# Transformer layer with NF4 weights on one core: the NF4 lookup as a chain of eight parametric-relu activations on ScalarE inside the FFN

### Which function is being tuned?

```python
NF4_CODE = [-1.0, -0.6961928, -0.5250731, ..., 0.7229568, 1.0]   # 16 values

def attn(x, wq, wk, wv, wo):
    q, k, v = heads(x @ wq.T), heads(x @ wk.T), heads(x @ wv.T)  # 32, 8, 8 heads of 128
    s = einsum('bhgnd,bhmd->bhgnm', q, k) / sqrt(128)
    s = where((j <= i) & (i - j < 64), s, -inf)
    return merge(softmax(s) @ v) @ wo.T

def dequant_nf4(q, absmax, shape):
    return (NF4_CODE[q.reshape(-1)].reshape(-1, 64) * absmax[:, None]).reshape(shape)

def ffn(x, gate_q, gate_absmax, up_q, up_absmax, down_q, down_absmax):
    Wg, Wu = dequant(gate), dequant(up)        # (1792, 512) each
    Wd = dequant(down)                         # (512, 1792)
    return (silu(x @ Wg.T) * (x @ Wu.T)) @ Wd.T

x = x + attn(layernorm(x), ...)
x = x + ffn(layernorm(x), ...)
```

### What does the change do?

The eight-line lookup on GpSimd and DVE, its buffers and the DRAM copy of the weights go. Codes are loaded straight into the buffer of the raw weights, and ScalarE turns a code into its NF4 value in place by eight dependent activations of 128x1024, each a parametric relu of a scaled and shifted input; DVE then multiplies by the scales, once for each of gate, up and down. In the FFN this is done for the next pair, three activations behind each of the eight Silus of this pair. The first pair is looked up within three steps of the attention, two activations behind each query copy. Its weights are split in the last attention iteration. All hardware loops over steps and pairs, on every engine, become unrolled code, and GpSimd's rounding of the hidden values gets a second, neutral operation.

```diff
-        w_ffn = nc.dram_tensor("w_ffn_dram", (MT, P, 3 * D), F32).ap()
...
+NF_OPS = 8
+NF_KNOTS = [
+    (0.07958031445741653, -0.5420195460319519, 1.1777211427688599),
+    (-1.0, 0.14906363189220428, 1.070391297340393),
...
+    (1.0, 0.3122097849845886, 2.5508170127868652),
+]
+NF_ZERO = 0.78175288438797
...
@@ sync: loads
+            def load_codes(p, raw, kinds):
+                for m in kinds:
+                    sp.dma_start(raw[:, :, m, :].bitcast(I32),
+                                 codes[2 * p:2 * p + 2, :, D * m:D * m + D].rearrange("t p d -> p t d")
+                                 ).then_inc(sem(f"codes{m}_loaded"), 16)
+            def load_absmax(p, am):
+                for t in range(2):
+                    for half in range(2):
+                        sp.dma_start(am[64 * half:64 * half + 64, t, :, :].rearrange("p m d -> p (m d)"),
+                                     absmax[2 * p + t:2 * p + t + 1, half, :].broadcast_to([64, 3 * D])
+                                     ).then_inc(sem("absmax_loaded"), 16)
...
-            with sp.Fori(0, N_KV - 2) as i:
-                iteration(i, 1, group(i, 1), group(i, 2), True)
+            iteration(None, 0, 0, 1)
+            load_codes(0, nf_raw0, range(3))
+            load_absmax(0, nf_am0)
+            for i in range(N_KV - 2):
+                iteration(i, 1, group(i, 1), group(i, 2))
...
-            for i in range(PAIRS):
-                if i:
-                    sp.wait_ge(sem("gateup_split"), i * 4)
-                    sp.wait_ge(sem("down_split"), i * 2)
-                sp.dma_start(wf_raw, w_ffn[2 * i:2 * i + 2].rearrange(
-                    "t p (m d) -> p t m d", m=3)).then_inc(sem("wf_loaded"), 16)
+            load_codes(1, wf_raw, range(3))
+            sp.wait_ge(sem("out_ready"), 4 * STEPS)
+            load_absmax(1, nf_am)
+            for p in range(2, PAIRS):
+                sp.wait_ge(sem("gateup_split"), 4 * p)
+                load_codes(p, wf_raw, range(2))
+                sp.wait_ge(sem("nf_dequantised"), 3 * p)
+                load_absmax(p, nf_am)
+                sp.wait_ge(sem("down_split"), 2 * p)
+                load_codes(p, wf_raw, (2,))
...
@@ gpsimd: nf_lines is gone
-            def iteration(i, it, nf, next_nf, last=False):
+            def iteration(i, it, last=False):
                 c = 2 * it
-                for m in range(1, NF_PER_STEP) if nf else ():
-                    nf_lines(i, it, m)
                 for j in range(BANKS):
                     normalise(i, c, j)
-                if nf:
-                    nf_lines(i, it, NF_PER_STEP)
                 split_wo(i, it)
-                for m in range(NF_PER_STEP + 1, NF_CHUNKS) if nf else ():
-                    nf_lines(i, it, m)
                 if not last:
                     split_qkv(i, it + 1, 0, 2)
+                else:
+                    pool.wait_ge(sem("nf_dequantised"), 3)
+                    split_wf(None, 0, nf_raw0, (0, 1), "gateup")
...
+                if last:
+                    split_wf(None, 0, nf_raw0, (2,), "down")
...
@@ gpsimd: round_h
-                                       1.0, None, ALU.mult).then_inc(sem("h_rounded"), 1)
+                                       1.0, 0.0, ALU.mult, ALU.add).then_inc(sem("h_rounded"), 1)
...
@@ scalar
+            def nf_chain(i, p, m, raw, k0, k1):
+                at = raw[:, :, m, :]
+                for k in range(k0, k1):
+                    scale, bias, alpha = NF_KNOTS[k]
+                    if k == 0:
+                        act.wait_ge(sem(f"codes{m}_loaded"), of_pair(i, p, 16, 16))
+                    else:
+                        act.wait_ge(sem("nf_step"), of_pair(i, p, 3 * NF_OPS, NF_OPS * m + k))
+                    act.activation(at, at if k else at.bitcast(I32), ACT.Prelu, bias=bias, scale=scale, alpha=alpha
+                                   ).then_inc(sem("nf_step"), 1)
+            def nf_first(m):
+                return {f"query{h}": [(lambda k: nf_chain(None, 0, m, nf_raw0, k, k + 2), 2 * h)]
+                        for h in range(GROUP)}
...
+            step(None, 2 * N_KV + 1, extra=nf_first(0))
...
+            step(None, STEPS - 4, extra=nf_first(1))
+            step(None, STEPS - 3, extra=nf_first(2))
...
+            def nf_next(i, p, n):
+                m, k = divmod(3 * n, NF_OPS)
+                nf_chain(i, p, m, wf_raw, k, min(k + 3, NF_OPS))
+                if k + 3 > NF_OPS:
+                    nf_chain(i, p, m + 1, wf_raw, 0, k + 3 - NF_OPS)
...
-            with act.Fori(0, PAIRS - 1) as i:
+            for i in range(PAIRS - 2):
                 for n in range(8):
                     silu(i, 1, n)
+                    nf_next(i, 2, n)
...
@@ vector: nf_least and nf_combine are gone
+            def nf_scale(i, p, m, raw, am):
+                at = raw[:, :, m, :]
+                dve.wait_ge(sem("nf_step"), of_pair(i, p, 3 * NF_OPS, NF_OPS * m + NF_OPS))
+                dve.wait_ge(sem("absmax_loaded"), of_pair(i, p, 64, 64))
+                dve.scalar_tensor_tensor(at, at, -NF_ZERO, am[:, :, m, :], ALU.add, ALU.mult
+                                         ).then_inc(sem("nf_dequantised"), 1)
...
+            def pair(i, p, ahead):
                 for n in range(8):
+                    inner(i, p, n)
                     if n:
+                        inner_lo(i, p, n - 1)
+                    if ahead and n in (3, 6):
+                        nf_scale(i, p + 1, n // 3 - 1, wf_raw, nf_am)
+                down(i, p, 0, 1)
+                inner_lo(i, p, 7)
+                down(i, p, 1, 3)
+                if ahead:
+                    nf_scale(i, p + 1, 2, wf_raw, nf_am)
+                down(i, p, 3, TILES)
...
@@ tensor: only the loops
-            with pe.Fori(0, N_KV - 2) as i:
+            for i in range(N_KV - 2):
                 step(i, 2)
                 step(i, 3)
```

More of the change, by code:

```diff
@@ L58 @@
 WO_COLS = GROUP * D
[L63 to L71, removed]
+NF_KNOTS = [
+    (0.07958031445741653, -0.5420195460319519, 1.1777211427688599),
+    (-1.0, 0.14906363189220428, 1.070391297340393),
+    (1.0, 0.16525204479694366, 1.2067636251449585),
+    (1.0, 0.21009011566638947, 1.5598063468933105),
+    (-1.0, 0.7546035647392273, 1.178746223449707),
+    (-1.0, 1.0483671426773071, 2.4557044506073),
+    (-1.0, 1.272669792175293, 1.5489296913146973),
+    (1.0, 0.3122097849845886, 2.5508170127868652),
 ]
+NF_ZERO = 0.78175288438797
 def times(i, c, per, off):
@@ L115, in build @@
         with ExitStack() as nf4:
-            nf_q = sb(nf4, "nf_q", [P, 2, CH], I32)
-            nf_am = sb(nf4, "nf_am", [P, 2, CH])
-            nf_line = sb(nf4, "nf_line", [P, 2, 8, CH])
+            nf_raw0 = sb(nf4, "nf_raw0", [P, 2, 3, D])
+            nf_am0 = sb(nf4, "nf_am0", [P, 2, 3, D])
+        wf_lo = sb(ctx, "wf_lo", [P, 2, 3, D], F32R)
         wf_hi = sb(ctx, "wf_hi", [P, 2, 3, D], F32R)
-        wf_lo = sb(ctx, "wf_lo", [P, 2, 3, D], F32R)
         with ExitStack() as att:
@@ L157, in build @@
             h_full = sb(ffn, "h_full", [P, 2, STEP])
+            nf_am = sb(ffn, "nf_am", [P, 2, 3, D])
         def bank_pair(name):
@@ L191, in load_wo @@
                 sp.dma_start(w_raw[:, 0:WO_COLS], w_o[g]).then_inc(sem("raw_loaded"), 16)
[L193 to L219, removed]
-                if nf:
-                    nf_load(i, it, 0)
-                    if i is not None or it:
-                        nf_store(i, it - 1, NF_CHUNKS - 1)
-                load_wo(i, it, g)
[L225 to L230, removed]
+            def load_codes(p, raw, kinds):
[3 more added lines that the diff above has]
+                                 ).then_inc(sem(f"codes{m}_loaded"), 16)
@@ new lines, in load_absmax, with iteration @@
+            def load_absmax(p, am):
[4 more added lines that the diff above has]
+                                     ).then_inc(sem("absmax_loaded"), 16)
+            def iteration(i, it, g, next_g):
+                load_wo(i, it, g)
+                if next_g is not None:
@@ L239, in _ @@
             load_x(8, 16)
-            iteration(None, 0, 0, 1, True)
-            with sp.Fori(0, N_KV - 2) as i:
-                iteration(i, 1, group(i, 1), group(i, 2), True)
[L243 to L253, removed]
-            sp.wait_ge(sem("wo_split"), 4 * ITS)
-            for i in range(PAIRS):
-                if i:
-                    sp.wait_ge(sem("gateup_split"), i * 4)
-                    sp.wait_ge(sem("down_split"), i * 2)
-                sp.dma_start(wf_raw, w_ffn[2 * i:2 * i + 2].rearrange(
-                    "t p (m d) -> p t m d", m=3)).then_inc(sem("wf_loaded"), 16)
+            iteration(None, 0, 0, 1)
[3 more added lines that the diff above has]
+                iteration(i, 1, group(i, 1), group(i, 2))
+            iteration(None, N_KV - 1, N_KV - 1, 0)
+            for i in range(N_KV - 1):
+                iteration(i, N_KV, group(i, 0), group(i, 1))
+            iteration(None, ITS - 1, N_KV - 1, None)
```

(160 more changed lines are left out.)

### What did one profiled run look like?

One profiled execution on the slowest core, in us unless ns is written; L12 is line 12 of the kernel. 1 busy time (PEld: TensorE's weight loads), 2 busy tenths in 40 slices (PEclk: granted clock), 3 DMA queues, 4 the chain that ended last, 5 costly groups with the idle time before them and its releaser, 6 DMA issues.

```text
span 1782.7 us, 26807 instructions
## 1 busy us (share of the span) xinstructions
PE 1689.3 (95%) x8452; PEld 1421.4 (80%) x8452; DVE 1065.1 (60%) x1959; ACT 545.3 (31%) x1624; POOL 979.2 (55%) x1442
## 2 busy tenths in 40 slices
PE   8798999899899979898999989899999999999999
PEld 7677878787787868687877878788888888888887
DVE  6767777677777676776667766744564233233233
ACT  3333433333343434333334433334431100100100
POOL 6667576666667673767566676623333343343341
PEclk8899999999999999999999999999999999999999
DMA  5212221322212221213222222211110010010002
GB/s 186 81 63 73 71 82 52 104 80 75 72 63 74 68 96 31 91 53 104 75 81 72 64 69 71 84 52 41 47 36 1 36 36 0 35 35 0 35 0 94
DMA packets 57999, 110.72 MB, mean 62 GB/s; under 512 B 7392, under 2 KB 41696, under 8 KB 53856
## 3 DMA queue, kind: packets, MB, share of 16 engines
q1 hardware_dynamic: 48736, 94.40, 15.7%
q10 hardware_dynamic: 9216, 15.73, 3.5%
HBM read 79.17 MB, written 15.20 MB: 53 GB/s over the span
## 4 chain that ended last, share of the span: by engine, by line
PE 62%; DVE 12%; POOL 10%; DMA 7%; issue 6%; SPq 2%; ACT 1%; POOLq 0%; DVEq 0%; ACTq 0%
PE ps_r L934 27%; PE ps_o L934 11%; PE ps_p L934 9%; PE ps_s L934 9%; DMA w_raw<-w_qkv_dram 5%; PE ps_s L1033 4%; POOL qkv_lo L321 3%; PE ps_p L1051 2%; POOL probs L370 2%; DMA nf_am<-absmax_dram 2%; POOL qkv_hi L317 2%; POOL nf_line L355 2%; DVE nf_line L672 2%; DVE nf_line L680 1%; DVE nf_line L671 1%
## 5 line engine op out<-in xcount | busy, mean ns | idle before, releaser
L934 PE MATMUL ps_r<-xnT_hi,qkv_hi 128*128 128x512 f32 x768 | 305.5, 398 | 2.7 <-DVE xnT_lo L644 1.4
L934 PE MATMUL ps_r<-xnT_lo,qkv_hi 128*128 128x512 f32 x768 | 301.5, 393 | 0.0
L934 PE MATMUL ps_r<-xnT_hi,qkv_lo 128*128 128x512 f32 x768 | 300.8, 392 | 0.0
L370 POOL TENSOR_TENSOR probs<-probs,rsum 128x512 f32<-128x512 f32 x128 | 135.2, 1058 | 254.9 <-DVE rsum L727 254.8
L523 ACT ACTIVATE probs<-masked_s,negmax 128x128 f32<-128x128 f32 x512 | 198.9, 391 | 201.0 <-DVE negmax L719 200.9
L934 PE MATMUL ps_r<-wo_hi,oT_hi 128*128 128x512 f32 x512 | 215.1, 420 | 0.2 <-DVE resid L792 0.2
L426 POOL TENSOR_SCALAR hT_hi<-h_full 128x512 fp32r<-128x512 f32 x56 | 95.2, 1699 | 215.2 <-DVE h_full L876 215.2
L1033 PE MATMUL ps_s<-kT,qT 128*128 128x128 f32 x1024 | 150.3, 304 | 59.8 <-DVE masked_s L711 55.0
L934 PE MATMUL ps_r<-wo_lo,oT_hi 128*128 128x512 f32 x512 | 204.6, 400 | 0.0
L934 PE MATMUL ps_r<-wo_hi,oT_lo 128*128 128x512 f32 x512 | 203.7, 398 | 0.0
L1033 PEld LDWEIGHTS ps_s<-kT,qT 128*128 128x128 f32 x1024 | 142.8, 213 | 72.7 <-DVE masked_s L711 63.7
(11 more groups left out here) (96 smaller groups left out, 3722.0 us busy)
## 6 DMA issues: line engine op xcount, KB each, us to landing
w_raw<-w_qkv_dram SPq DMA_DIRECT2D x15, 1536.0 KB, 8.9
w_raw<-w_o_dram SPq DMA_DIRECT2D x16, 1024.0 KB, 4.9
vshift<-vtile ACTq DMA_DIRECT2D x48, 256.0 KB, 3.8
nf_q<-codes_dram SPq DMA_DIRECT2D x84, 128.0 KB, 2.3
nf_am<-absmax_dram SPq DMA_DIRECT2D x168, 64.0 KB, 2.8
w_ffn_dram<-nf_line SPq DMA_DIRECT2D x84, 128.0 KB, 1.7
w_raw<-w_ffn_dram SPq DMA_DIRECT2D x7, 1536.0 KB, 6.2
out_dram<-resid SPq DMA_DIRECT2D x16, 256.0 KB, 2.0
```

The source lines that it names most:

```text
L370: pool.tensor_tensor(p, p, rsum[:, j, :, None].broadcast_to([P, 4, P]), ALU.mult).then_inc(sem("normalised"), 1)
L934: last = pe.matmul(ps, s, m, start=(a == 0), stop=(a == n - 1))
```

### How long did it take before?

| | before |
|---|---|
| time, median of 3 (lowest to highest) | 1779.22 us (1779.1 to 1780.46) |
| the profiled execution, first to last instruction | 1782.7 us |
| TensorE (PE) busy | 1689.3 us (95%) |
| VectorE (DVE) busy | 1065.1 us (60%) |
| GpSimd (POOL) busy | 979.2 us (55%) |
| ScalarE (ACT) busy | 545.3 us (31%) |
| mean granted TensorE clock | 0.974 |

### What happened to the run time?

Change in run time: -6.0%.

| | before | after |
|---|---|---|
| time, median | 1779.16 us (1778.96 to 1780.46) | 1672.34 us (1671.26 to 1672.98) |
| the profiled execution, first to last instruction | 1782.7 us | 1669.5 us |
| mean granted TensorE clock | 0.974 | 0.999 |

The ratio is 0.940 (0.9386 to 0.9413): the kernel is 106.8 us faster.

What follows compares the result with a forecast made beforehand. TensorE was taken to bound the attention wherever its operands are ready, and to be nearly never idle in the FFN. About 100 us gained in the attention less 9 us given back led to 1688 us, range 1668 to 1722 us.

Steps and rivals of the forecast that it cites:

- The mechanism: Attention: the lookup's minima and maxima stand ahead of the masking in DVE's in-order queue; TensorE waits 54.4 us for masked scores.
- The price of the attention: Attention, 60 to 1160 us: matmuls 0.204 us apart with the lookup should run at 0.185 us, gaining about 100 us.
- The sum of the forecast: Whole kernel: about 100 us gained in the attention, 9 us given back, giving 1688 us.
- The 9 us for the chain: Three attention steps with eight activations each between query copies, and settling the first FFN pair's order: 9 us given back.
- room for the chain: FFN: three chain steps and a Silu take about 4.2 us and fit into the 5.5 us between two Silus.
- The rival for a slower kernel: FFN: two table loads per slot and 1.6 us chain steps add 120 us, ending about 1808 us; chance of slower 0.06.
- unrolling matters little: All engines' loops: unrolling costs or gives little, since TensorE's named waits are not at loop ends; no size given.

### Why was the prediction right?

**The cause.** The kernel gained 106.8 us (1779.16 to 1672.34 us) because the NF4 lookup left the instruction queues of DVE and GpSimd in the attention; on ScalarE, mostly in the FFN, it is free. With the lookup left out altogether the kernel before took 1673.4 us, no more than 1.1 us from the changed kernel. With its loops unrolled and the lookup in place it took 1782.0 us, beside 1780.2 us without unrolling. With the change made but the loops kept, and scaled copies in place of the parametric relus, it took 1672.1 us. So the whole gain is that the lookup no longer stands in those two queues during the attention. How much of it belongs to the other engine and how much to the other stage is not shown: no run put the old lookup into the FFN, or the whole chain of activations into the attention.

**The mechanism, said to be the lookup's instructions ahead of the masking in DVE's queue, was right, but it had two sides.** A lookup chunk holds DVE's queue for its eight instructions and for the wait until GpSimd's lines are there; scores that TensorE has finished are masked behind it. The runs that shortened one side or the other fall in one order by that holding time (DVE's lookup instructions plus DVE's wait for lines, in sum):

| kernel | lookup instructions + wait for lines on DVE | time |
|---|---|---|
| before | 400 + 161 = 561 us | 1779 us |
| lookup's loads and stores left out | 433 + 88 = 521 us | 1750 us |
| GpSimd's lines on 8 columns | 347 + 75 = 422 us | 1712 us |
| DVE's lookup on 8 columns | 186 + 140 = 326 us | 1689 us |
| no lookup | 0 | 1673 us |

The three partial gains, 30, 66 and 91 us, add up to more than the whole 107 us: the two sides meet in one wait, and shortening either of them takes nearly all of it away. TensorE's wait for the masking falls from 55 us to 6.4 us with short DVE instructions and to 2.2 us with short GpSimd lines.

The holding time is not the whole account, though. The kernel with short GpSimd lines waits least for the masking and is still 23 us slower than the one with short DVE instructions. It waits for the normalised probabilities instead, 32.8 us against 15.3 us (17.0 us in the kernel before). GpSimd makes them in its own queue, behind the lookup's lines and the split of the next weights, and there it stood 171.8 us for the lookup's scales and 54.8 us for those weights to be loaded (116.5 and 13.5 us before). That these waits delay the probabilities is likely from the order of the queue; no run shows it by itself.

One wait of the kernel before, in the order of the timeline (start, duration, what ended the idle time):

```profile
637.28 0.40 POOL L349 TENSOR_SCALAR nf_line<-nf_q 128x256 f32<-128x256 int32 x1 [4.09 <-DMA nf_am<-absmax_dram]
...
640.10 0.39 PE L934 MATMUL ps_r<-wo_hi,oT_lo 128*128 128x512 f32 x1
641.29 0.87 POOL L363 TENSOR_SCALAR nf_line<-nf_line 128x256 f32<-128x256 f32 x2 [0.19 <-POOL nf_line L355]
642.20 0.42 DVE L670 SCALAR_TENSOR_TENSOR nf_line<-nf_line 128x256 f32<-128x256 f32 x1 [5.83 <-POOL nf_line L363]
...
642.54 0.83 DVE L671 TENSOR_TENSOR nf_line<-nf_line 128x256 f32<-128x256 f32 x1
643.18 1.31 POOL L321 TENSOR_TENSOR qkv_lo<-w_raw,qkv_hi 128x512 fp32r<-128x512 f32 x1
643.29 1.48 DVE L672 SCALAR_TENSOR_TENSOR nf_line<-nf_line 128x256 f32<-128x256 f32 x1
...
644.69 0.82 DVE L673 TENSOR_TENSOR nf_line<-nf_line 128x256 f32<-128x256 f32 x1
...
645.44 0.68 DVE L711 TENSOR_TENSOR masked_s<-ps_s,mask 128x512 f32<-128x512 f32 x1
...
646.17 3.78 PE L1033 MATMUL ps_s<-kT,qT 128*128 128x128 f32 x16 [5.68 <-DVE masked_s L711]
```

TensorE is out of work at 640.5 us. GpSimd has waited 4.09 us for the load of the chunk's scales, and DVE stands 5.83 us for GpSimd's lines. DVE then does four lookup instructions, three of them stretched from 0.42 us to between 0.8 and 1.5 us beside GpSimd's split of the weights, and only then masks. The 16 matmuls behind it take 3.78 us at a granted clock of 0.51; such a group takes 2.0 us at full clock after the change.

**The price of the attention, taken from the spacing of the matmuls, was right.** The steps without lookup had 0.185 us between matmuls, those with it 0.204 us, and after the change the same stretches of the attention run at 0.185 us. Taking spacing instead of idle time alone mattered: of the 113 us between the profiled spans 66 us are idle time, and 47 us are the same matmuls at a better clock (mean granted clock 0.974 before, 0.999 after). After an idle stretch of 5.7 us the granted clock was 0.51 for 4 us; so a wait of several us is paid for a second time, in slower matmuls. The Trainium skill, "TensorE: Matmul & The Clock Gate", section "Loop structure matters more than you think", names a long wait for DMA between matmuls as what takes the clock down to its lower level; here the wait is for DVE, and the trace agrees, with that 0.51.

**The terms that were mis-sized.** The sum of the forecast, 100 us of gain in the attention less 9 us for the chain in its new place, was too small on two terms. The 9 us for the chain could not be measured (1672.3 us with the chain, 1673.4 us with no lookup at all). And the sum let the lookup begin to cost at 60 us, at the mean rate of 9%, which is 40 us x 9% = 4 us for the first 100 us. But DVE does lookup instructions from 31.5 us on, and the start costs more than the mean: the kernel before issued 241 matmuls in the first 60 us and 146 in the next 40 us, the changed one 264 and 211 (260 and 211 with no lookup at all), which is 88 x 0.185 = 16 us. Both errors point the same way; together they are 9 + 12 = 21 us, and the measured 1672 us lies 16 us under the forecast of 1688 us. The 5 us left over are about what the two profiled executions, from which these counts come, stand further apart (113 us) than the timed medians (107 us).

**The FFN has room for the chain, as forecast.** TensorE is busy 438 us of 440 us in the FFN both before and after (1946 and 1945 matmuls). A chain step took 1.06 us, under the bound of twice 0.60 us; Silu and three steps take 3.7 us of the 5.4 us from one Silu to the next (the forecast had 4.2 of 5.5 us). The Trainium skill, "ScalarE: Activation LUTs", section "What ACT_TABLE_LOAD costs", gives 186 ns + 0.833 ns a column for an activation with immediate scale and bias, so an estimate by that page is 1.04 us; the trace agrees within 2%.

**The rival for a slower kernel, different tables for Silu and the chain, did not come true.** There are two table loads at the Silu before and two after, and the chain's steps follow each other without a load; two in each of the 48 slots would have been 96.

**That unrolling matters little was right:** 1.001 (1.000 to 1.0021) alone, and nothing lost with the loops kept (1672.1 us).

### What carries over to other kernels?

Side work that is cheap on a half-idle engine still delays what stands behind it in that engine's queue, for its own instructions and for everything that it waits for. Price it by the spacing of the bottleneck's instructions with and without it, not by busy shares (here DVE was 60% busy), since the idle time of TensorE comes back a second time as a lower clock. Put such work on an engine and into a stage where the queue has slack between two deadlines: here 3.2 us of activations in gaps of 4.9 us cost nothing.

### What did the runs show of the hardware that was not expected?

- A DVE lookup instruction of 128x256 took 0.42 us with GpSimd quiet (eight in a row from 886.3 us of the kernel before), and three in a row took 0.82 to 1.48 us beside GpSimd's split of the weights (from 642.5 us). The means of the eight instructions lay between 0.52 and 0.68 us. The Trainium skill, "GPSIMD Engine Reference", section "Specifications", says that GpSimd shares its SBUF interfaces with DVE and contends with DVE instructions of two SBUF inputs; the trace agrees, with those 0.82 to 1.48 us.
- Cutting 256 columns to 8 saved only half: DVE's lookup instructions fell from 0.60 us to 0.28 us in the mean (400 to 186 us for 672).
- GpSimd's rounding of 128x512 with one operation took 1.70 us before, 1.70 us too with the whole lookup left out, and 0.82 us with a second, neutral operation after the change. It is off the critical path here (the FFN took the same time), and no run isolated it.
